# Feed-forward of each stretch computed inside it, kept in DRAM and added by an accumulating DMA, in a Mamba layer on 8 cores

**Trace summary.** How to read it: one execution, slowest core, us unless ns; L and a number is a source line. 1 busy time by engine, 2 the same in 40 slices (tenths; PEclk the granted TensorE clock), 3 DMA queues, 4 the chain that set the end, 5 groups by cost and what they waited for, 6 DMA issues and landing times.

```text
span 2663.1 us, 61478 instructions; the slowest of 8 cores (2648.6 to 2663.1 us)
## 1 busy us (share of the span) xinstructions
PE 2163.0 (81%) x20096; PEld 1415.1 (53%) x20096; DVE 2416.0 (91%) x1338; ACT 2059.1 (77%) x2473; POOL 1612.1 (61%) x1432
## 2 busy tenths in 40 slices
PE   2677787777788888888779888988878888888868
PEld 1354555555555555555456555555555555555533
DVE  1598999899999999999999999999999999999946
ACT  4577888778688888888788888888868888888822
POOL 0544545444766666666786667666696666666642
PEclk9899999999899999999999999999989999999989
DMA  7499999889899999999999999999989998999864
GB/s 135 95 143 154 178 169 174 149 152 155 198 200 196 187 183 182 193 202 196 206 173 192 192 202 204 196 191 194 201 156 183 192 188 187 187 191 181 166 174 127
DMA packets 1117541, 474.20 MB, mean 178 GB/s; under 512 B 1049584, under 2 KB 1049840, under 8 KB 1117040
## 3 DMA queue, kind: packets, MB, share of 16 engines
q1 hardware_dynamic: 1099856, 410.95, 81.8%
q0 software_dynamic: 17376, 59.32, 9.5%
HBM read 207.74 MB, written 57.44 MB: 100 GB/s over the span
## 4 chain that ended last, share of the span: by engine, by line
PE 23%; DVE 19%; DMA 18%; issue 18%; ACT 8%; POOL 8%; SPq 5%; DVEq 1%; ACTq 0%; POOLq 0%
DVE hb L966 18%; PE pM_t L562 8%; DMA hT_d<-hb 6%; SPq L349 4%; PE pM_t L645 3%; PE pY_t L545 3%; PE pX_b L525 3%; DMA hT_c<-hb 2%; DMA hT_b<-hb 2%; ACT dA_c L833 2%; DMA hT_a<-hb 2%; DMA xres<-x 2%; PE pX_a L525 2%; POOL hb L1079 2%; POOL CD L1060 2%
## 5 line engine op out<-in xcount | busy, mean ns | idle before, releaser
L1079 POOL TENSOR_TENSOR hb<-hb,Cbc 128x1024 bf16<-128x1024 bf16 x256 | 543.9, 2125 | 158.1 <-DVE hb L966 128.4
L966 DVE TENSOR_TENSOR_SCAN hb<-dA_c,carry,pX_a 128x1024 bf16<-128x1024 f32 x192 | 447.8, 2332 | 49.7 <-PE pX_a L525 23.1
L966 DVE TENSOR_TENSOR_SCAN hb<-dA_b,carry,pX_b 128x1024 bf16<-128x1024 f32 x192 | 447.7, 2332 | 6.6 <-PE pX_b L525 3.5
L966 DVE TENSOR_TENSOR_SCAN hb<-dA_a,carry,pX_a 128x1024 bf16<-128x1024 f32 x192 | 445.6, 2321 | 6.7 <-PE pX_a L525 6.6
L966 DVE TENSOR_TENSOR_SCAN hb<-dA_d,carry,pX_b 128x1024 bf16<-128x1024 f32 x192 | 445.6, 2321 | 3.2 <-PE pX_b L525 2.6
L562 PE MATMUL pM_t<-xnT,wx 128*128 128x512 bf16 x1024 | 300.3, 434 | 18.9 <-DMA xnT<-h_xnT 9.0
L562 PE MATMUL pM_t<-xnT,wz 128*128 128x512 bf16 x1024 | 257.0, 384 | 0.8 <-ACT dt_b L869 0.8
L525 PE MATMUL pX_b<-BD,dtuT_b 128*128 128x128 bf16 x2048 | 168.6, 229 | 82.9 <-DVE hb L966 80.9
L525 PE MATMUL pX_b<-BD,dtuT_a 128*128 128x128 bf16 x2048 | 162.7, 224 | 83.5 <-DVE hb L966 81.7
L525 PE MATMUL pX_a<-BD,dtuT_b 128*128 128x128 bf16 x2048 | 163.2, 225 | 77.5 <-DVE hb L966 74.9
L1075 POOL CAST carry<-hb 128x1 f32<-128x1 bf16 x192 | 39.4, 205 | 307.0 <-DVE hb L966 307.0
(11 more groups left out here) (211 smaller groups left out, 5459.1 us busy)
## 6 DMA issues: line engine op xcount, KB each, us to landing
ygt<-h_yg SPq DMA_DIRECT2D x28, 512.0 KB, 5.6
xres<-x POOLq DMA_DIRECT2D x28, 512.0 KB, 6.6
wo_a<-h_WoU SPq DMA_DIRECT2D x25, 512.0 KB, 5.5
wo_b<-h_WoU SPq DMA_DIRECT2D x25, 512.0 KB, 5.4
wo_c<-h_WoU SPq DMA_DIRECT2D x25, 512.0 KB, 5.3
wo_d<-h_WoU SPq DMA_DIRECT2D x25, 512.0 KB, 5.1
wo_e<-h_WoU SPq DMA_DIRECT2D x25, 512.0 KB, 5.5
wo_f<-h_WoU SPq DMA_DIRECT2D x25, 512.0 KB, 5.8
```

What stands on the lines that cost most here:

```text
L966: vector.tensor_tensor_scan(out=hb[:, hb_of(g), :], data0=dA[g % NE][:], data1=pXt[g % 2][:], initial=first, op0=ALU.mult, op1=ALU.add).th ...
L1079: gpsimd.tensor_tensor(out=h, in0=h, in1=Cbc[:, k, :], op=ALU.mult).then_inc(gH, 1)
```

**Timings so far.**

| what | value |
| --- | --- |
| median time (2 runs, 2676.78 to 2707.56) | 2692.17 us |
| profiled execution, its own time | 2665.02 us |
| its span | 2663.1 us |
| spans of the 8 cores | 2648.6 to 2663.1 us |
| granted TensorE clock by core | 0.946 to 0.956 |
| busy: DVE, PE, ACT, POOL | 2416.0, 2163.0, 2059.1, 1612.1 us |
| DMA moved | 474.20 MB; of it 410.95 MB by the queue of the hardware issues (81.8% of 16 engines' span), 59.32 MB by that of the software issues (9.5%) |

**Computes.**

```python
def attn(x, W_in, W_dt, b_dt, A_log, D, conv_w, conv_b, W_out, ln_g, ln_b):
    residual = x
    proj = einsum('bld,od->blo', x, W_in)
    x_s, z, B_s, C_s, dt = split(proj, [2048, 4096, 4112, 4128])
    x_s = silu(causal_depthwise_conv4(x_s, conv_w) + conv_b)
    dt = softplus(einsum('blr,dr->bld', dt, W_dt) + b_dt)
    A = -exp(A_log)
    # h = exp(dt*A) * h + dt*B*x_s;  y = sum_n C*h  (16 states), + x_s * D
    y = selective_scan(x_s, dt, A, B_s, C_s, D) * silu(z)
    out = residual + einsum('bld,od->blo', y, W_out)
    mu, var = mean(out), var(out)
    return (out - mu) * rsqrt(var + 1e-5) * ln_g + ln_b

def ffn(x, CB, SCB, bias):
    return einsum('bsk,nk->bsn', x, CB) * (SCB / 127) + bias

xn = layernorm(x)                      # x: (8, 4096, 1024)
result = x + attn(xn, ...) + ffn(xn, CB, SCB, bias)
```

**Modification.** A buffer `h_ff` in DRAM holds the feed-forward of every token, with its scale and bias and the bias of the layer norm already applied. In steps 6 to 13 of the first stretch PE computes the feed-forward of that stretch's eight tiles (16 matmuls of 128x512 a step) from the `xnT` in SBUF; ACT copies it to `rr`, POOL scales it, adds the biases and stores it. In the later stretches the 8 feed-forward matmuls of a step belong to a tile of the stretch that is running, one stretch ahead of the projection in the same step, so that `xnt` is loaded once a stretch instead of once a tile; POOL scales, adds and stores that half. Where POOL added bias and feed-forward to the residual before, one accumulating DMA a tile now adds `h_ff` to `xres`. Behind the last scan a tile does its 32 matmuls of projection alone; POOL adds the stored feed-forward to `x`, and DVE loses two operations. There the last block of channels is read from SBUF instead of DRAM, PSUM has four buffers, and the loads are issued by SP in another order.

```diff
@@ -59,6 +59,7 @@
     h_Wx = dscr("h_Wx", [NJ, 128, NK * 128], BF16)
     h_Wz = dscr("h_Wz", [NJ, 128, NK * 128], BF16)
     h_dt = dscr("h_dt", [NW, 128, T], BF16)
+    h_ff = dscr("h_ff", [L, D], F32)

     stk = ExitStack()
     ent = stk.enter_context
...
@@ -177,6 +180,20 @@
             q = o_step(s - 1)
             return q // 2 if q is not None and q % 2 == 1 else None

+        FF0 = 6
+
+        def ff_tile(s):
+
+            return s - FF0 if FF0 <= s < FF0 + NTB else None
+
+        def m_taken(s):
+
+            if s < FF0:
+                return 0
+            if s < NJ:
+                return min(s - FF0 + 1, NTB)
+            return NTB + min(s, NSTEP - 1) - NJ + 1
+
         def first_phase(s):

             if (s + 1) % NJ == 0:
@@ -269,9 +286,11 @@

             return q // 2 % 2 == 0

+        ff_slots = (0, 1, 4, 5)
+        ff_units = (0, 1, 6, 7)
         wo_slot = {k: k for k in range(6)}
         wo_loads = [(k, k, None) for k in range(6)]
-        wo_count = [1] * 6
+        wo_count = [1, 1, 1, 1, 2, 2]
         wo_use = []
         for q_ in range(NOQ):
             for r_, unit_ in enumerate(wo_units(q_)):
@@ -285,15 +304,16 @@


         ygt_tail = [ygt[:], hb[:, 0:2, :].rearrange("p a (b c) -> p (a b) c", c=128)]
-        xres_tail = [xres, dA[0]]
-        out_tail = [rr, ysb]
-        pO_tail = [(pYt, pM), (pXt[0], pXt[1])]
+        x_tail = [dA[0], dA[1]]
+        ff_tail = [CD[:, 2 * k:2 * k + 2, :, :].rearrange("p a b c -> p (a b c)").bitcast(F32) for k in range(2)]
+        out_tail = [dA[2], ysb]
+        pO_tail = [pYt, pM, pXt[0], pXt[1]]

         def wo_tail(u):

             if u < 6:
                 return wo[wo_slot[u]][:]
-            k = u - 6
+            k = u - 8
             return BD[:].rearrange("p a b c -> p (a b c)")[:, k * 2048:(k + 1) * 2048].rearrange("p (k o) -> p k o", o=512)


@@ -334,11 +354,19 @@
                     return
                 unit, slot, use = wo_loads[l]
                 if use is None:
-                    sync.wait_ge(qWS, 16 * 12)
+                    sync.wait_ge(qWS, 16 * 8)
+                    if slot >= 4:
+                        sync.wait_ge(pFF, 2 * NTB)
                 else:
                     sync.wait_ge(pOU, use + 1)
                 src = h_WoU[unit].rearrange("p (k o) -> p k o", o=512)
                 sync.dma_start(out=wo[slot][:], in_=src).then_inc(qWO[slot], 16)
+
+            def ff_load(k):
+
+                sync.wait_ge(qWF, 16 * 4)
+                src = h_WoU[ff_units[k]].rearrange("p (k o) -> p k o", o=512)
+                sync.dma_start(out=wo[ff_slots[k]][:], in_=src).then_inc(qWO[ff_slots[k]], 16)

             def turn_h(g):

@@ -405,8 +433,10 @@

                     if q is not None and q % 2 == 1 and n in (0, 2, 4, 6, 8, 10):
                         wo_load(6 + 3 * (q - 1) + n // 2)
-                    if s == NJ - 1 and n in (5, 7, 9, 11, 13, 15):
+                    if s == NJ - 1 and n in (9, 11, 13, 15):
                         wo_load((n - 5) // 2)
+                    if s == FF0 - 1 and n in (5, 7, 9, 11):
+                        ff_load((n - 5) // 2)
                     if q is not None and q % 2 == 0 and n == (9 if j == 0 else 1):

                         t = q // 2
@@ -416,13 +446,12 @@
                             for k in range(2):
                                 sync.wait_ge(qYS[k], 16 * (NJ // 2) * (t // NTB + 1))
                         sync.dma_start(out=ygt[:], in_=h_yg[:, :, tok(t)]).then_inc(qYT[0], 16)
-                    if q is not None and q % 2 == 0 and n == 3:
-                        t = q // 2
-                        if t >= 1:
-                            sync.wait_ge(pOU, 6 * q)
-                        if t == 0:
-                            sync.wait_ge(qXS[0], 16 * NTB)
-                        sync.dma_start(out=xnt[:], in_=h_xnT[:, :, tok(t)]).then_inc(qXL, 16)
+                    if w >= 1 and j == NJ - 4 and n == 3:
+
+                        if w >= 2:
+                            sync.wait_ge(pOU, 6 * NJ * (w - 1))
+                        sync.wait_ge(qXS[1], 16 * NTB * w)
+                        sync.dma_start(out=xnt[:], in_=h_xnT[:, :, tok(NTB * w + NTB - 1)]).then_inc(qXL, 16)
                     if n == 1 and j == NJ - 1 and s >= 0 and w + 1 < NW:

                         sync.wait_ge(qDS, 16 * NTB * (w + 1))
@@ -446,6 +475,10 @@

                         if n == 10:
                             sync.wait_ge(pZ, 2 * s + 4)
+                            if w == 0:
+                                sync.wait_ge(pFF, 2 * NTB)
+                            if w >= 1:
+                                sync.wait_ge(pOU, 6 * (s - NJ))
                             sync.wait_ge(qXS[1], 16 * NTB * (w + 1))
                         for k in {10: (0, 1), 15: (6, 7)}.get(n, (n - 9,)):
                             sync.dma_start(out=xnT[:, k, :], in_=h_xnT[:, k, (w + 1) * T:(w + 2) * T]).then_inc(qXW[k], 16)
@@ -463,26 +496,36 @@
                         sync.dma_start(out=h_C_of(ts), in_=Cev).then_inc(qCS, 16)
                         sync.dma_start(out=h_dt[ts // NTB][:, tok(ts % NTB)], in_=dte[:]).then_inc(qDS, 16)

-            yg_store(NSTEP)
+            sync.wait_ge(pOU, 6 * NOQ)
+            sync.wait_ge(qYS[0], 16 * (NSTEP // 2))
+            sync.wait_ge(qYS[1], 16 * (NSTEP // 2 - 1))
+            sync.dma_start(out=ygt_tail[0][:, 0:NJ - 1, :], in_=h_yg[:, 0:NJ - 1, tok(NOT)]).then_inc(qYT[0], 16)
             sync.wait_ge(pX, NG)
-            for u in (8, 9, 10, 11, 6, 7):
+            for u in (8, 9, 10, 11):
                 sync.dma_start(out=wo_tail(u), in_=h_WoU[u].rearrange("p (k o) -> p k o", o=512)).then_inc(qWT, 16)
-            for k in range(2):
-                sync.wait_ge(qYS[k], 16 * (NSTEP // 2))
-            sync.wait_ge(pOU, 6 * NOQ)
-            sync.dma_start(out=ygt_tail[0], in_=h_yg[:, :, tok(NOT)]).then_inc(qYT[0], 16)
+            sync.wait_ge(vS, NG)
+            sync.dma_start(out=x_tail[0][:], in_=x[tok(NOT), :]).then_inc(qX3[0], 16)
             sync.wait_ge(pY, NT * NSTEP)
             sync.wait_ge(pYK, 4 * NSTEP)
-            sync.dma_start(out=ygt_tail[1], in_=h_yg[:, :, tok(NOT + 1)]).then_inc(qYT[1], 16)
+            sync.wait_ge(qFS, 16 * (NTB + NOQ - 2))
+            sync.dma_start(out=ygt_tail[1][:, 0:NJ - 1, :], in_=h_yg[:, 0:NJ - 1, tok(NOT + 1)]).then_inc(qYT[1], 16)
+            sync.dma_start(out=x_tail[1][:], in_=x[tok(NOT + 1), :]).then_inc(qX3[1], 16)
+            for k in range(2):
+                sync.dma_start(out=ff_tail[k], in_=h_ff[tok(NOT + k), :]).then_inc(qFL[k], 16)
             for k in range(NTB):
                 i = NOT + k
                 if k + 2 < NTB:

-                    sync.wait_ge(pT, 2 * k + 1)
-                    sync.dma_start(out=ygt_tail[k % 2], in_=h_yg[:, :, tok(i + 2)]).then_inc(qYT[k % 2], 16)
+                    sync.wait_ge(pT, k + 1)
+                    sync.dma_start(out=ygt_tail[k % 2][:, 0:NJ - 1, :], in_=h_yg[:, 0:NJ - 1, tok(i + 2)]).then_inc(qYT[k % 2], 16)

                 sync.wait_ge(vO, k + 1)
                 sync.dma_start(out=out[tok(i), :], in_=out_tail[k % 2][:]).then_inc(qO[k % 2], 16)
+                if k + 2 < NTB:
+                    sync.dma_start(out=x_tail[k % 2][:], in_=x[tok(i + 2), :]).then_inc(qX3[k % 2], 16)
+                    if k + 2 == NTB - 1:
+                        sync.wait_ge(qFS, 16 * (NTB + NOQ))
+                    sync.dma_start(out=ff_tail[k % 2], in_=h_ff[tok(i + 2), :]).then_inc(qFL[k % 2], 16)
             sync.wait_ge(qO[2], 16 * NOT)
             sync.wait_ge(qO[0], 16 * (NTB // 2))
             sync.wait_ge(qO[1], 16 * (NTB // 2))
@@ -590,16 +633,29 @@
                     if k == 0:
                         tensor.wait_ge(qWO[slot], 16 * count)
                     c = unit % 6
-                    lhs = xnt[:, 4 * c + k, :] if c < 2 else ygt[:, 4 * (c - 2) + k, :]
+                    own = xnt[:] if q % NJ >= NJ - 2 else xnT[:, :, tok(q % NJ // 2)]
+                    lhs = own[:, 4 * c + k, :] if c < 2 else ygt[:, 4 * (c - 2) + k, :]
                     ins = tensor.matmul(M0 if m < split else M1, lhs, wo[slot][:, k, :], start=(m in (0, split)), stop=(m in (split - 1, 23)))
                     if k == 3:
                         ins.then_inc(pOU, 1)
+
+            def ff_half(k, m0, m1):
+
+                for m in range(m0, m1):
+                    h, kk = divmod(m, NK)
+                    slot = ff_slots[2 * h + kk // 4]
+                    if k == 0 and kk % 4 == 0:
+                        tensor.wait_ge(qWO[slot], 16)
+                    ins = tensor.matmul((M0, M1)[h], xnT[:, kk, tok(k)], wo[slot][:, kk % 4, :], start=(kk == 0), stop=(kk == NK - 1))
+                    if kk == NK - 1:
+                        ins.then_inc(pFF, 1)

             for s in range(-1, NSTEP):
                 w, j = divmod(s, NJ)
                 p = s + 1
                 pw, pj = divmod(p, NJ)
```

(173 more changed lines are left out.)

2 lines of the change are left out of this document (removed).

**Estimate beforehand.** The prediction took DVE to set the pace of the body. From some 2670 us, 29 us gained behind the last scan, less 3 us for the first stretch and 3 for DMA, gave 2648 us, range 2624 to 2682.

**After the run.** The edit cost 1.1% of the run time.

The changed kernel took 2711.87 us (median of 12 runs, 2698.83 to 2761.01), the kernel before 2680.46 us (median of 10, 2667.53 to 2763.85) in the same sessions. The ratio is 1.011, with a 95% interval of 1.0077 to 1.0142: slower by about 30 us, and outside the range of 2624 to 2682 us. (Both medians hold a few disturbed runs; the ratio doesn't.)

The account below looks back on a forecast made before the run.

Parts of the forecast that it names:

- gain behind the last scan: Output stage behind the last scan: earlier start, shorter tile periods and a shorter last tile save 29 us in all.
- charge for the first stretch: Eight steps of the first stretch: 16 more matmuls, two POOL passes and an ACT copy each, charged 3 us.
- one for DMA: About 24 MB net more DMA on busy engines may delay the transposes DVE waits for, charged 3 us.
- the rival: Every step: accumulating loads and stores hold back transposes and POOL's order, 1.5 us over 56 steps, 2725 us; chance 0.05.
- about 8 us a tile: Output stage behind the last scan: DVE becomes the limit, and a tile takes about 8 us instead of 10.35.
- 11 at the start: Output stage behind the last scan starts 11 us sooner, with the projection's last block from SBUF and loads issued earlier.
- 16.5 in seven periods: Output stage behind the last scan: seven tile periods, shortened from 10.35 to about 8 us, save 16.5 us.
- 1.4 at the end: Output stage behind the last scan: the end of the last tile saves 1.4 us.
- The statistics waited for the tile before: Start of the output stage: statistics must wait for POOL's last addition of the previous tile, until about 2569 us.

**Why the prediction was wrong.**

**The main cause.** The prediction was 2648 us, about 23 us faster; measured was a ratio of 1.011 (1.0077 to 1.0142), about 30 us slower. The gain behind the last scan came, but the steps lost more. The largest loss is this: the change put a third pass, a wait and a store's issue on POOL (GpSimd) between the arrival of the residual and POOL's product with C, once for each of the 48 half-tiles whose output stage runs in the steps. In the odd steps, in which POOL already waits for `x`, that product starts 18.1 us after the step's first scan instead of 15.7. PE runs its stream in order, and there the matmul on that product stands ahead of the input products for the next scans: PE's wait for it rose from 31.4 to 82.5 us on the slowest cores. The scans on DVE waited for PE 47.2 us in the odd steps instead of 16.5 (means over the cores), and these steps got 28.8 us longer.

Two runs show it from both sides. With the two POOL passes over the feed-forward left out and all DMA kept, the ratio to the kernel before was 0.9999 (0.9966 to 1.0032) and PE's wait 23.7 us. With nothing but POOL's two additions moved ahead in the old kernel, it was 1.0093 (1.0065 to 1.0122), PE's wait 79.3 us, and the odd steps 28.6 us longer.

**The second cause, in the even steps.** In the even steps POOL's product did not move (13.3 us after the first scan), and moving POOL's additions ahead in the old kernel cost them nothing. They got 21.9 us longer because the accumulating load is issued there, 14.9 us after the first scan, and the transposes in flight beside it land late: 4.1 to 4.5 us instead of 1.9 to 2.5. DVE's wait for transposes in these steps rose from 1.2 to 18.5 us. Without the loads it was 3.2 us and the even steps took 894.4 us (895.4 before, 917.3 changed).

**Where the reasoning failed.** The sum had a gain behind the last scan, a charge for the first stretch and one for DMA, but no term for POOL in steps 16 to 63. POOL was busy 61% of the span, and the amount of work on it hardly changed there (one half-width addition less, the issues of a store and of the accumulating load more); its place in time did. Delayed transposes and POOL's order were named together only in the rival, with 1.5 us a step. Measured in the profiles were 50.7 us over 48 steps (28.8 in the odd and 21.9 in the even ones, means over the cores), 1.06 us a step. The rival was right in direction and in both mechanisms; it had the chance of 0.05 for slower by over 2%. The outcome, 1.1% slower, lies within 2%, which had 0.86, but it came there by a loss that the forecast did not have: that was luck. By the profiles the parts add up to 44.8 us, not 30, since the profiled execution of the changed kernel was one of its longer ones and that of the kernel before a short one; the sizes of the parts are uncertain by up to that difference.

The Trainium skill ("Perfetto Trace Analysis", section "Identifying the Most-Contended Engine") takes the engine with the highest occupancy as the one to work on, and its section "Optimization Strategy" then has the gaps on that engine followed back to the instruction whose semaphore ends them. The traces agree with the second step: DVE was busy 91% and POOL 61% of the span before, and following DVE's gaps back by way of PE led to POOL's product.

**Behind the last scan: right in kind, the saving 5 us too large.** The prediction had about 8 us a tile and 29 us saved in all: 11 at the start, 16.5 in seven periods, 1.4 at the end. Measured were 8.4 us a tile (10.35 before) and 23.6 us (115.5 to 91.9): 8.2 at the start, 13.8 in the periods, 1.8 at the end, all means over the cores. The statistics waited for the tile before, as foreseen, and that tile waited 6.4 us for the accumulating load; without these loads the stage lasted 87.0 us.

**The first stretch: mis-sized.** 3 us were charged, 18.6 were measured (10.6 in steps 0 to 5, 6.9 in steps 6 to 13, 1.1 in steps 14 and 15); in three other runs with the same code in steps 0 to 5, these were 5.9 to 10.1 us longer than before. The larger part was not looked at: three loads of a row to all partitions, 512 KB each, moved from steps 11, 12 and 13 to steps 0, 1 and 2, on top of the weight loads issued in the same place. With the row loads moved alone in the old kernel, steps 0 to 5 got 7.4 us longer, DVE's wait for transposes in them rose from 7.8 to 14.0 us, and steps 6 to 13 got 2.5 us shorter; its ratio was 1.0024 (1.0002 to 1.0046). Against that run, steps 6 to 13 of the changed kernel are 9.4 us longer, which is the price of the feed-forward work there; that this is due to PE, POOL or DMA was not separated.

**DMA: the traffic right, its cost too small, and its size open.** 3 us were charged for 24 MB more on busy queues, by delayed transposes. It was 27.5 MB, and the delayed transposes came, in the even steps and by the accumulating loads. What they cost in time is less sure than that they cost it. Without these loads the ratio was 1.0081 (1.0047 to 1.0116), some 8 us below the changed kernel, of which 4.9 stand behind the last scan; the intervals overlap. With POOL's passes left out as well, two runs of 2652.30 and 2654.61 us stand some 12 us below the 2666.11 us with the passes alone left out, without an interval. The profiles show 22.9 us less in the even steps. They also show 18.3 us less there when only POOL's passes are left out; why DVE's wait for transposes then fell to 8.6 us stays open.

**What the loss is not.** It is not the amount of work or DMA in the steps. With POOL's feed-forward passes and store moved behind the product with C, and nothing left out, steps 48 to 63 took 594.2 us (593.2 before, 611.5 changed), and the even steps of all stretches 900.4 us: the accumulating load then goes out 3.9 us later and delays a transpose that DVE does not wait for. The kernel as a whole was slower still with that edit (1.0195, 1.0125 to 1.0265), since in the two stretches before, POOL then waited for its late store (6.2 us in one such step) before it loaded `x`, ACT waited for `x`, and the exponentials behind it came late.

**What to carry to other kernels.**

An engine at 60% can set the time of a loop when another engine waits for it in program order: before adding to it, find in the timeline what it delivers next and who waits for that, and how much slack lies between (here PE waited 0.44 us for the product in one step even before the change, so there was none). Put new work behind such a delivery, and then check the next thing that the engine must start in time, here a load whose buffer the late store still held. A transfer that "only" moves to another place is a change too: look at what is issued there already, and at who waits for the transfers that it will meet. With the accumulating load issued 3.9 us later in the step (and the store before it later too), DVE's wait for transposes in the even steps was 0.4 us instead of 18.5.
